# Cell exponents from 32-row strips, four heads in each, placed by transfers through DRAM

### What does this kernel compute?

```python
log_f = jax.nn.log_sigmoid(fg)
log_f_cum = concatenate([zeros, jnp.cumsum(log_f, axis=2)], axis=2)
fg_mat = log_f_cum - jnp.transpose(log_f_cum, (0, 1, 3, 2))
log_D = where(ltr, fg_mat[:, :, 1:, 1:], -inf) + jnp.transpose(ig, (0, 1, 3, 2))
max_log_D = jnp.max(log_D, axis=-1, keepdims=True)
D = jnp.exp(log_D - max_log_D)
C = (qh @ kh.T / sqrt(dh)) * D
Cn = C / (jnp.maximum(jnp.abs(C.sum(-1, keepdims=True)), jnp.exp(-max_log_D)) + EPS)
h = Cn @ vh
```

### What was edited?

Each partition strip of 32 rows now holds four heads. `key_rows_` has ones in rows 0 to 2 of a strip and the three parts of the four heads' key rows in rows 3 to 14; it is the weight. `time_rows` has the three parts of each head's time row in rows 0 to 2 and constants of -1 and 0 in rows 3 to 14, which pick the head; it is what moves. So one pair of matmuls over 32 rows replaces two pairs over 96. VectorE's six copies in each half go away. Instead ScalarE's queue stores the parts to a tensor in DRAM (2 transfers a half), and fetches them into the strips (12 transfers a half: 4 of key rows, 8 of time rows). GpSimd fills the constants at the start and the ones in each half.

```diff
-    plan += st("gate_place", 0) + st("out", 19) + st("w_split", 11) + st("accumulate", 19)
+    plan += st("gate_place", 0) + st("out", 19) + st("w_split", 11) + st("gate_fetch", 0) + st("accumulate", 19)
...
-    plan += flat(stage_d(1)) + st("warm", 1) + flat(stage_d(2)[:3])
+    plan += flat(stage_d(1)[:3]) + st("gate_fetch", 1) + flat(stage_d(1)[3:]) + st("warm", 1) + flat(stage_d(2)[:3])
...
-        mb = sb("mb", [96, B, 2 * S], BF16)
+        time_rows = sb("time_rows", [P, 2, 4, S], BF16)
+        key_rows_ = gtmp[:, 3, :].bitcast(BF16).rearrange("p (b t) -> p b t", b=2)
...
# GpSimd
+            gp.wait_ge(s["sel_made"], 1)
+            for b in range(2):
+                seq.add(gp.tensor_scalar(time_rows[:, b, :, :], sel[:, :].unsqueeze(2).broadcast_to([P, 4, S]), -1.0, 1.0,
+                                         ALU.mult, ALU.mult))
...
+            def gate_scan(n):
+
+                gp.wait_ge(s["em_in"], n + 1)
+                if n == 1:
+                    gp.wait_ge(s["e_done"], 16)
+                gp.memset(key_rows_[:, :, :], 1.0).then_inc(s["ones_placed"], 1)
...
# TensorE, cell_exponent
-                pe.wait_ge(s["mb_ready"], 3 * 2 * (n + 1))
+                pe.wait_ge(s["rows_placed"], 16 * 12 * (n + 1))
...
-                for q in range(2):
-                    pe.matmul(bank[:, bk, S * q:S * q + S], sel[:, 0, h + q:h + q + 1].broadcast_to([96, P]), mb[:, b, 0:S],
-                              start=False, stop=False, skip_group_check=True)
+                strip = slice(32 * (h // 4), 32 * (h // 4) + 32)
                 for a in range(2):
                     m = pe.matmul(bank[:, bk, :].rearrange("p (q t) -> p q t", q=2)[:, :, P * a:P * a + P],
-                                  mb[:, b, S + P * a:S + P * a + P], sel[:, 1, h:h + 2].unsqueeze(2).broadcast_to([96, 2, P]),
+                                  key_rows_[strip, b % 2, P * a:P * a + P], time_rows[strip, b % 2, h % 4:h % 4 + 2, P * a:P * a + P],
                                   start=False, stop=(a == 1), skip_group_check=True)
...
# ScalarE
+            def gate_place(n):
+
+                act.wait_ge(s["parts_split"], n + 1)
+                for b in range(2):
+                    act.dma_start(gate_dram[n, b], npart[64 * n + 32 * b:64 * n + 32 * b + H, :, :]).then_inc(s["rows_stored"], 16)
+
+            def gate_fetch(n):
+
+                act.wait_ge(s["rows_stored"], 32 * (n + 1))
+                act.wait_ge(s["ones_placed"], n + 1)
+                for i in range(4):
+                    src = gate_dram[n, :, 4 * i:4 * i + 4, :, :]
+                    act.dma_start(key_rows_[32 * i + 3:32 * i + 15, :, :], src[:, :, :, S:2 * S].rearrange("b h q t -> (h q) b t")).then_inc(s["rows_placed"], 16)
+                    for b in range(2):
+                        act.dma_start(time_rows[32 * i:32 * i + 3, b, :, :], src[b, :, :, 0:S].rearrange("h q t -> q h t")).then_inc(s["rows_placed"], 16)
...
# VectorE
+                own = identf[:, :].rearrange("p (i r) -> p i r", r=32)[:, :, 3:15].rearrange("p i (h q) -> p h i q", h=4)
+                v.tensor_reduce(sel[:, :], own, AX.XY, ALU.add).then_inc(s["sel_made"], 1)
...
-                seq.add(v.tensor_tensor(npart[r, 2, :], rest, npart[r, 1, :], ALU.subtract))
-
-            def gate_place(n):
-                seq.wait()
-                for q in range(3):
-                    for b in (2 * n, 2 * n + 1):
-                        v.tensor_copy(mb[32 * q:32 * q + 32, b, :], npart[32 * b:32 * b + 32, q, :]).then_inc(s["mb_ready"], 1)
+                v.tensor_tensor(npart[r, 2, :], rest, npart[r, 1, :], ALU.subtract).then_inc(s["parts_split"], 1)
```

More of the change, by code:

```diff
@@ L330, in flamingo_layers @@
         tri = sb("tri", [P, P], BF16)
-        sel = sb("sel", [96, 2, H], BF16)
+        sel = sb("sel", [P, 4])
         dexp = sb("dexp", [P, 2, 512])
@@ L411, in flamingo_layers @@
         part_dram = nc.dram_tensor("part_dram", (2, 4, 3, P, HALF), BF16, kind="Internal").ap()
+        gate_dram = nc.dram_tensor("gate_dram", (NH, 2, H, 3, 2 * S), BF16, kind="Internal").ap()
         names = """ctx_loaded0 ctx_loaded1 x_loaded0 x_loaded1 qkb_loaded mask_loaded bv_loaded small_loaded late_loaded router_loaded gate_loaded
@@ L421, in flamingo_layers @@
             mx_quant mx_turned mx_evac kl1 qh1 q_split0 q_split1 ctx_v_placed
-            gates_done gate_z gate_abs em_in em_out ge_turned ge_copied mb_ready
+            gates_done gate_z gate_abs em_in em_out ge_turned ge_copied sel_made ones_placed parts_split rows_stored rows_placed
             decay_in decay_out decay_spread qstate_ready keys_ready state_done state_ready
@@ L635, in _ @@
                              pattern=[[1, NE], [-1, NE]], channel_multiplier=0).then_inc(s["later_made"], 1)
-            seq.add(gp.memset(sel[:, :, :], 0.0))
+            gp.wait_ge(s["sel_made"], 1)
+            for b in range(2):
+                seq.add(gp.tensor_scalar(time_rows[:, b, :, :], sel[:, :].unsqueeze(2).broadcast_to([P, 4, S]), -1.0, 1.0,
+                                         ALU.mult, ALU.mult))
             gp.wait_ge(s["x_beta"], NT)
@@ L743, in state @@
                 gp.tensor_tensor(heads, heads, decay.unsqueeze(2).broadcast_to([P, H, HD]), ALU.mult).then_inc(s["keys_ready"], 1)
-            steps = dict(w_split=w_split, x_split=x_split, mx_grids=mx_grids, q_split=q_split, state=state, quantise=quantise)
+            steps = dict(gate_scan=gate_scan, w_split=w_split, x_split=x_split, mx_grids=mx_grids, q_split=q_split, state=state, quantise=quantise)
             for name, i in plan:
@@ L1294, in _ @@
                          bias_turn=bias_turn, cell_values_copy=cell_values_copy, w_split=w_split, x_split=x_split, xt=xt, route=route,
-                         gate=gate, mx_turn=mx_turn, q_high=q_high, gate_rows=gate_rows, gate_decay=gate_decay,
+                         gate=gate, mx_turn=mx_turn, q_high=q_high, gate_rows=gate_rows, gate_decay=gate_decay, gate_place=gate_place, gate_fetch=gate_fetch,
                          turn_gates=turn_gates, cell_exponent=cell_exponent, cell_normalise=cell_normalise, q_turn=q_turn, gate_up=gate_up)
@@ L1765, in _ @@
                          q_split=q_split, gate_rows=gate_rows, gate_scan=gate_scan, gate_split=gate_split,
-                         gate_place=gate_place, spread=spread, state=state, cell_score=cell_score,
+                         spread=spread, state=state, cell_score=cell_score,
                          centre=centre, cell_normalise=cell_normalise, cell_mid=cell_mid, cell_out=cell_out,
```

### Where does the old version spend its time?

One profiled execution on the slowest core, in us unless ns is written; L12 is line 12 of the kernel. 1 busy time (PEld: TensorE's weight loads), 2 busy tenths in 40 slices (PEclk: granted clock), 3 DMA queues, 4 the chain that ended last, 5 costly groups with the idle time before them and its releaser, 6 DMA issues. The chain is left out here.

```text
span 440.3 us, 6890 instructions
## 1 busy us (share of the span) xinstructions
PE 394.8 (90%) x2416; PEld 246.0 (56%) x2416; DVE 333.6 (76%) x841; ACT 155.8 (35%) x235; POOL 139.6 (32%) x160
## 2 busy tenths in 40 slices
PE   6899878999999999999979999998979789776875
PEld 2476546645556656666557677764634267542443
DVE  3488638987957679498896758689795965799895
ACT  3456534524412112512443333331126264340331
POOL 4008960058704403534432524034012130011330
PEclk9999999999999999999978999999899899989898
DMA  8820010013132221404978730980001970000001
GB/s 272 250 90 1 2 33 1 2 45 112 38 96 95 72 71 49 141 2 149 222 188 134 124 98 6 185 122 0 1 0 37 131 98 2 2 1 12 25 13 48
DMA packets 33714, 32.69 MB, mean 74 GB/s; under 512 B 3876, under 2 KB 32784, under 8 KB 33680
## 3 DMA queue, kind: packets, MB, share of 16 engines
q1 hardware_dynamic: 31088, 28.99, 29.4%
q0 software_dynamic: 992, 1.68, 1.2%
q10 hardware_dynamic: 1600, 1.57, 1.1%
HBM read 28.04 MB, written 4.19 MB: 73 GB/s over the span
## 5 line engine op out<-in xcount | busy, mean ns | idle before, releaser
L929 PE MATMUL bank<-xnT,wexp 128*128 128x512 f32 x192 | 88.5, 599 | 0.0
L929 PEld LDWEIGHTS bank<-xnT,wexp 128*128 128x128 f32 x192 | 35.9, 192 | 35.7 <-issue 34.7
L955 PE MATMUL bank<-wexp,wT 128*128 128x256 f32 x192 | 51.2, 391 | 2.2 <-DVE x L1547 2.1
L1218 ACT ACTIVATE silu_sb<-bank 128x512 f32<-128x512 f32 x32 | 19.1, 597 | 84.1 <-PE bank L929 84.1
L610 POOL TENSOR_TENSOR mx_grid<-parts,bl 128x1024 bf16<-128x1024 fp8e4 x9 | 17.2, 1910 | 88.1 <-DVE parts L1746 88.1
L595 POOL TENSOR_TENSOR mxraw<-mxraw,mx_grid 128x512 f32<-128x512 f32 x12 | 15.3, 1274 | 91.3 <-DVE mx_grid L1581 91.3
L1414 DVE TENSOR_SCALAR probs<-probs,hi 128x512 f32<-128x512 f32 x64 | 35.3, 603 | 11.8 <-ACT probs L1168 11.7
L1168 ACT ACTIVATE probs<-bank 128x1024 f32<-128x1024 f32 x32 | 32.2, 1025 | 31.2 <-PE bank L841 31.2
L955 PEld LDWEIGHTS bank<-wexp,wT 128*128 128x128 f32 x192 | 35.9, 195 | 12.5 <-issue 8.6
L841 PE MATMUL bank<-qrep,krep 32*128 32x256 f32 x256 | 33.9, 393 | 1.4 <-issue 1.0
L841 PEld LDWEIGHTS bank<-qrep,krep 32*128 32x128 f32 x256 | 22.8, 184 | 12.6 <-issue 10.9
(11 more groups left out here) (276 smaller groups left out, 793.6 us busy)
## 6 DMA issues: line engine op xcount, KB each, us to landing
wexp<-in_L_ffn_W SPq DMA_DIRECT2D x28, 256.0 KB, 4.1
krep<-part_dram SPq DMA_DIRECT2D x32, 128.0 KB, 5.5
qrep<-part_dram SPq DMA_DIRECT2D x32, 128.0 KB, 5.2
wexp<-in_L_ffn_Wg SPq DMA_DIRECT2D x14, 256.0 KB, 4.4
part_dram<-parts POOLq DMA_DIRECT2D x4, 384.0 KB, 3.0
part_dram<-parts SPq DMA_DIRECT2D x4, 384.0 KB, 4.2
x<-in_x ACTq DMA_DIRECT2D x2, 512.0 KB, 7.8
ctx<-in_ctx SPq DMA_DIRECT2D x2, 512.0 KB, 7.3
```

What stands on the lines that cost most here:

```text
L929: mm = pe.matmul(bank[:, bk, :], lhs, rhs, start=(kk == 0 and q == 0), stop=(kk == KC - 1 and q == len(terms) - 1))
L955: mm = pe.matmul(bank[:, 2 + pair, D * t:D * t + D], hid[k % 2][m][:, col:col + P], wexp[:, k % WR, 2, m, :], start=(m == 0), stop=(m == 1))
L1218: act.activation(silu_sb[:, w % 2, :], bank[:, 0, :], ACT.Silu if direct else ACT.Tanh, scale=1.0 if direct else 0.5).then_inc(s["sigmoid_ ...
```

### How fast was the old version?

| | |
|---|---|
| time, median of 3 runs | 444.5 us (442.64 to 454.96) |
| the profiled execution, time and span | 442.02 us, 440.3 us |
| busy: PE / DVE / ACT / POOL | 90% / 76% / 35% / 32% |
| three-part rows copied to `mb` (L1636, 12 copies) | 4.0 us on DVE |
| pairs of matmuls over 96 rows in the exponents (L1025, L1022) | 64 matmuls each, 12.2 and 12.3 us |
| small transfers `bif` (0.1 KB), issue to landing | 1.8 us |
| `part_dram<-parts` (384 KB), POOL's queue and SP's | 3.0 us and 4.2 us |
| `krep`, `qrep` from `part_dram` (128 KB) | 5.5 us and 5.2 us |

### What was predicted before the run?

The prediction took TensorE to set the pace where the exponents stand. It summed -7.0 + 6 + 2.5 + 1 = +2.5 us on 444.5, so 447 us, 8 times in 10 between 440 and 453 us.

### What happened to the run time?

Slower: a run takes 6.7% more time than it did.

The changed kernel took 473.2 us (472.12 to 474.43, 4 runs) against 444.44 us, a ratio of 1.0668 (95% interval 1.0624 to 1.0712): 28.8 us slower. The profiled execution took 474.22 us, with a span of 472.5 us. Of the executions profiled there those without transfers (452.8 us) and with filled waits (472.1 us) lay about 3 us above their kernels' medians, and that with the competing loads held back was a slow one (468.0 us, where the three others took 456.6 to 461.2), so their stretches add up to more than the medians do.

What follows compares the result with a forecast made beforehand.

Steps and rivals of the forecast that it cites:

- half 0's arrival: Before half 0's first exponent: fetched rows land near 242.5 us, wanted at 236.6 us, so TensorE stands about 6 us.
- a gain of 7.0 us: In both halves' exponents: one pair of matmuls fewer over 32 banks takes 7.0 us off, all on the path.
- the slow products behind half 1's stand: Half 1's exponents: the sum held no term for slower matmuls there; only half 0 got one.
- half 1's at 1 us: Before half 1's first exponent: rows land near 356 us, wanted at 354.9 us, adding about 1 us.
- the length of the transfers: Stores land about 3 us after their start; half 0's fetches, all issued near 240.2 us, land near 242.5 us.
- Twelve issues: ScalarE's fetches in half 0: 0.46 us per issue, starting near 234.5 us and all issued near 240.2 us.
- 1.8 us of small transfers: Earlier small transfers' time, used to put half 0's stores at about 3 us from start to landing.
- 0.22 us a bank: TensorE's exponents: step from one pair's start to the next, taken as each removed pair's worth over 32 banks.
- VectorE's copies: Half 1, in a stretch VectorE bounds: their removal is worth 1.87 us, used up by the rows' late landing.
- slow products behind the first stand: Half 0's exponents: a low granted clock after TensorE's stand slows the matmuls, adding 2.5 us.

### Why was the prediction wrong?

The prediction was 447 us, with no clear difference; the kernel took 473.2 us against 444.4. Three steps failed: it sized half 0's arrival at under half of what it was, it counted a gain of 7.0 us that did not come, and it put the slow products behind half 1's stand at nothing.

**Main cause, the rows' way through DRAM.** With the stores and fetches left out and the strips kept, the kernel took 449.6 us, so about 24 of the 28.8 us hang on them. They act in two ways. TensorE stood 13.1 us in half 0 and 10.0 us in half 1 for the last fetch, and behind each stand its granted clock was at the lower of its two levels. The prediction put half 0's delay at 6 us and half 1's at 1 us; from the parts to the first exponent the changed kernel took 14.0 and 6.2 us more than the kernel before. The step that failed was the length of the transfers, "3 us from the stores' start to their landing" and 2.3 us for the last fetch: they took 6.7 and 8.2 us. Twelve issues, on the other hand, took 4.1 us and not 5.7.

**Why the transfers took so long: they shared the DMA engines.** The prediction had read that these were 89% busy there, and had still leaned on 1.8 us of small transfers, which ran near 50 us with the DMA engines 3% busy. In the changed kernel SyncE began eight loads of 128 KB in the same microsecond as ScalarE's first fetch (240.4 and 239.8 us). With these, and the loads of expert weights behind them, held back until the fetches had landed, the last fetch took 1.5 us from issue to landing and not 8.2, and the kernel 457.7 us and not 473.2. This is shown for the fetches. That the store's 6 us have the same cause is likely (SyncE issued eight loads of 128 KB from 229.9 to 233.5 us, around the stores), but was not tried. The Trainium skill (DMA: Bandwidth & Descriptors, Queues, rings and completion order) says that each DMA engine takes turns between the queues that have work, one packet at a time. The trace agrees in that the fetches, on ScalarE's queue, were slowed by loads on SyncE's: 8.2 us beside them and 1.5 us without.

**The gain of 7.0 us from the missing pair did not exist.** The prediction took 0.22 us a bank, the step between two pairs of equal height. It did not ask what the product that stays costs on a strip of 32 rows. With the transfers left out, half 0's exponents and what is woven in took 46.7 us with the strips and 46.1 us before, at the full clock: nothing gained. With the same pair over 128 rows they took 43.1 us, 3.0 us less than before, which is near the 3.5 us forecast for half 0. At full height the next weights load while the product in front still streams; between a product of 128 rows and one on a strip of 32 they do not, in either direction, and each exponent pays 0.20 us (0.63 us against 0.43). By this the strips cost 3.5 us in half 0. In the whole kernel without transfers, changing the height alone took it from 449.6 to 438.0 us. Of these 11.5 us the weight loads are 32 x 0.20 = 6.4 us. The rest goes with the clock: the mean granted clock was 0.950 over the ten runs with strips and 0.964 over the four at full height, and in the two profiles the lower clock in half 1's exponents lasted 13.6 and 3.4 us. That the strips are what keeps it low is not shown. At full height the kernel stood 8.2 us under the 446.2 us of the kernel before, near the 8.9 us that the pair and VectorE's copies were given together: their sizes were about right but for the strip. The Trainium skill (TensorE: Matmul & The Clock Gate, Part 3, The mechanism) says that weights are loaded ahead when they go to rows that the running product does not use, or to the background weight buffer. The trace agrees for strip rows that lie under a running product of 128 rows (the load stood 0.26 us). Full-height loads behind full-height products do run ahead (0.00 us behind the start of the product in front), which fits the background buffer; why a strip's load does not use it is open.

**The clock was forecast in half 0 and forgotten in half 1.** The prediction added 2.5 us for slow products behind the first stand. With TensorE kept busy during the stands by products that nobody reads, the stretch of half 0's exponents fell from 49.1 to 46.7 us, so 2.4 us. That is the size forecast, though it stood for a stand of 6 us and the stand was 13.1 us, so there is luck in the number. In half 1 the same run had 22.7 us where the changed kernel had 30.2, so 7.5 us that the sum did not hold. That kernel took 468.8 us, only 4.4 us less than the changed one, mostly because its fillers in half 1 put the first exponent 5.2 us later.

**VectorE's copies** were worth what was said: without transfers half 1's first exponent came 9.9 us behind the parts and not 11.8, 1.9 us less. In the changed kernel this could not show, as TensorE stood for the fetches. With the competing loads out of the way half 1's first exponent still came 12.5 us behind the parts: there VectorE's next product waited 2.4 us for ScalarE, which had been waiting for the stores and issuing the fetches.

Put together, term by term: the missing pair gave about nothing and not -7.0 us (at the full clock half 0's exponents took 0.5 us more than before and half 1's 0.9 us less). Half 0's arrival took 14.0 us and not 6, half 1's 6.2 us and not 1, the lower clock 2.4 us and not 2.5 behind the first stand and 7.5 us and not 0 behind the second. The profiles add 1.2 us between the halves and 1.3 us ahead of it all, and come to 32.2 us of span.

### What carries over to other kernels?

The worth of a matmul taken away is the step between its neighbours as they will stand, not the step between equals: one product on a 32-row strip between products of 128 rows cost 0.20 us more than the same product over 128 rows, as much as the pair that it saved. A round trip through DRAM on the critical path is sized by what else the DMA engines hold at that time (8.2 us against 1.5 us for the same fetch), and its wait is paid a second time in TensorE's clock unless something keeps the engine busy; fillers must be counted from when their bank is free. Before operands go through DRAM, look for a producer early enough, or order the large loads behind the small ones (that took 15.5 of the 28.8 us back).

### What did the runs show of the hardware?

- A weight load in front of a 32-row strip stands until the strip's own product begins when the product before it covers 128 rows: 10.0 us of such stands over 32 exponents, 0.6 us at full height, both without transfers.
- The same small fetch took 8.20 us from issue to landing beside eight loads of 128 KB, and 1.52 us with these and the weight loads behind them held back.
- A transfer of a few rows took 0.30 us to issue on ScalarE's queue, where 128 KB loads took 3.64 / 8 = 0.46 us on SyncE's.
- The lower clock can last far longer than the stand in front of it: 13.6 us behind stands of 2.1 and 1.7 us in the kernel without transfers, against 3.4 us in the same kernel with full-height products. The kernel before stood 2.9 and 1.7 us at the same place and kept a granted clock of 1.00 in its exponents. These are single executions, and what makes the difference is open.
